# Cross-attention and mixture of experts on one core: expert outputs stored to two places per token, read back without a gather

## The chip, the cores and the metric

The kernel runs on one core of one Trainium2 chip. The metric is device time in microseconds (us) of one execution; lower is better. Engines are named as in the profile: PE is TensorE (matrix products; PEld its weight loads), DVE is VectorE, ACT is ScalarE, POOL is GpSimd, SP is SyncE, whose queue issues most of the transfers here. Memory off the core is called DRAM below.

## The reference

There are 128 x 128 = 16384 tokens of 256 features. `x` is the stream of tokens, `ctx` the context of the same shape.

```python
x = x + attention(layernorm(x), ctx, ctx)        # 16 heads of 16, softmax over the 128 keys of a batch
h = layernorm(x)
score = sigmoid(h @ gate_w + gate_b)             # 16 experts
values, experts = top_k(score, k=2)
values = values / sum(values)
moe = sum_k values[k] * mlp(h, experts[k])       # mlp: (silu(h @ wg) * (h @ wu)) @ wd, width 128
out = x + (h + mlp(h, shared) + moe)
```

The layer norms have no learned scale. All of it is fp32 but for the scores of the attention, which are built from pairs of fp16 halves.

## The kernel before

A **batch** is 128 tokens; there are 128 batches. Every engine has its own program, and the order of the work is the order in which that program is written; semaphores join the engines. The helper `for_all_steps` writes out the first two turns of a loop, then a loop on the chip whose turn holds 8 steps (4 in some loops), then the last steps. `i.before(n)` is the batch that entered the pipeline n steps earlier, and a step of an engine works on several batches of different age. With 8 steps to a turn, steps 16 to 119 of the 128 run in the loop, which makes 13 turns.

The program has three stages.

**Attention and routing** (one step a batch). Per step DVE takes the maxima of the scores, the statistics of two layer norms, the top two experts, and the row (`slot_int`) at which each of a token's two copies shall lie in the DRAM table `expert_in`, where every expert has a region of its own. POOL raises a variance to the power -0.5 for both norms (`norm_pow`, L474, instruction `mv`), adds a bias to `x` (`x_res`, L507), keeps a running count (`seen`, L514), and issues two indirect DMAs (`scatter`, L487) that store the normalised tokens `xn2` to the rows in `slot_int`, one for each of the two experts. A small addition without a use (`spare_pool`, L469) stands ahead of each of them. POOL's order in a step is: scatter of batch i-13, `x_res`, `mv` for the next batch, `seen`, `mv` for batch i-10. DVE's order has `xn`, which needs the first of these `mv`, ahead of `slot_int`.

Behind the last batch DVE makes tables from the counts: which expert each tile of 128 rows has and at which row it begins.

**Experts** (one step a tile, 272 tiles). SP loads a tile of `expert_in` (L419), PE turns it, multiplies it by the expert's gate and up weights (L1188), turns the product (L1193) and multiplies by the down weights (L1197); ACT and DVE work in between. DVE copies the result to `ye` (L971), and ACT's queue stores it to row after row of `expert_out` (L647). A tile that overlaps the one before it computes some rows twice. Meanwhile POOL works out, for all tokens, where in `expert_out` their two results lie (L526 to L534).

**Last stage** (one step a batch). POOL copies two row numbers (`gather_row`, L544) and issues two indirect DMAs that gather the two expert results of each token (L558). SP loads the stream (`x1_back`, L428) and stores the output (L432). ACT and PE recompute the norm and the shared expert, whose hidden product PE turns (L1216) and ACT copies (L663) ahead of the down product (L1212). DVE adds everything up, six instructions a batch (L982 to L1008), with first the gathered rows of expert 1 (`part`, L982), then those of expert 2 (`part2`, L992), then the shared expert (`total`, L1003).

All POOL instructions stand in one queue, in order:

```python
for k, (dst, signal) in enumerate(((first, first_in), (second, second_in))):
    g.indirect_dma_start(dst[i.slot4][:], None, ys_dram[:, :], bass.IndirectOffsetOnAxis(
        ap=gather_row[i.slot4][:, k:k + 1], axis=0)).then_inc(signal[i.slot4], 16)
```

Of the kernel before, what the change touches and what calls it, by code (L numbers as in the profile page):

```python
# [91 lines left out]
def xattn_moe_kernel(nc, x, ctx_t, wq_t, wq_b, wk_t, wk_b, wv_t, wv_b, wo_t, wo_b,  # L92
# [28 lines left out]
    TABLE_STEPS = 16  # L121
    STAIR_STEPS = 4
# [5 lines left out]
    ys_dram = nc.dram_tensor("expert_out", [TILES * P, D], fp32).ap()  # L128
# [3 lines left out]
    with ExitStack() as stack:  # L132
# [40 lines left out]
        slot_all = sb("slot_all", [P, BATCHES, TOP_K])  # L173
        expert_all = sb("expert_all", [P, BATCHES, TOP_K])

# [7 lines left out]
        spare_pool, spare_dve = two("spare_pool", [P, 1]), two("spare_dve", [P, 1])  # L183
# [32 lines left out]
        rank2 = two("rank2", [P, TOP_K, E])  # L216
        slot_int = [sb(f"slot_int{n}", [P, TOP_K], u32) for n in range(4)]
# [10 lines left out]
        edge = sb("edge", [P, 2, E + 1])  # L228
        jump = sb("jump", [P, 2, E + 1])
        out_shift = sb("out_shift", [P, E + 1])  # L230
        shift_part = sb("shift_part", [P, BATCHES * TOP_K])
        shifted = sb("shifted", [P, BATCHES * TOP_K])
# [12 lines left out]
        def carved(room, first, n, shape=(P, D)):  # L245
# [6 lines left out]
        tsh, gsh, hsh, hsh_t = (carved(v_room, 10 * D + 2 * n * I, 2, (P, I)) for n in range(4))  # L252

        out_row = sb("out_row", [P, BATCHES * TOP_K], u32)
        gather_row = [sb(f"gather_row{n}", [P, TOP_K], u32) for n in range(4)]

        first, second = carved(q_room[0], 0, 4), carved(q_room[0], 4 * D, 4)
        x1_back, both = carved(q_room[1], 0, 4), carved(q_room[1], 4 * D, 4)
        centred, xn3 = carved(k_room[0], 0, 2), carved(k_room[0], 2 * D, 2)
        xn3_t = carved(k_room[0], 4 * D, 2, (P, DC, P))  # L260
        total = carved(k_room[0], 6 * D, 2)
        part, part2 = carved(k_room[1], 0, 2), carved(k_room[1], 2 * D, 2)
        ye = carved(k_room[1], 4 * D, 2)
# [30 lines left out]
        stood = [sem(f"stood{n}") for n in range(2)]  # L294
        sent = [sem(f"sent{n}") for n in range(2)]
# [13 lines left out]
            negated counted packed_done table tables_turned tables_kept shift_done gate_done  # L309
            xe_turned xe_kept ge_made te_done ge_done he_done he_turned he_kept ye_made ye_done  # L310
            centred_done xn3_done both_done xn3_turned xn3_kept gsh_made tsh_done gsh_done hsh_done
            hsh_turned hsh_kept shared_made gather_row_done part_done part2_done
# [3 lines left out]
        ye_out, total_out = ([sem(f"{name}{n}") for n in range(2)] for name in ("ye_out", "total_out"))  # L316
        x1_in, first_in, second_in = (
            [sem(f"{name}{n}") for n in range(4)] for name in ("x1_in", "first_in", "second_in"))
# [18 lines left out]
        def _(sp):  # L337
# [36 lines left out]
            def fill(n):  # L374

                sp.wait_ge(consts, 2)
                for e in range(2 * E * n // FILLS, 2 * E * (n + 1) // FILLS):
# [30 lines left out]
            for n in range(2):  # L408
                sp.wait_ge(sent[n], 16 * BATCHES)
# [4 lines left out]
            def tile_step(i):  # L414
                if i.slot4 == 0:
                    first_rows[:] = read_registers(mybir.EngineType.SP, row_tab[0:1, bass.ds(i.number, 4)],
                                                   E * REGION - P)
                after(sp, S["xe_turned"], i.before(4))
                sp.dma_start(xe[i.slot4][:], xs_dram[bass.ds(first_rows[i.slot4], P), :]  # L419
                             ).then_inc(xe_in[i.slot4], 16)  # L420

            for_all_steps(sp, TILES, 0, tile_step, 4)


            def last_step(i):
                if i.exists():
                    after(sp, S["both_done"], i.before(4))
                    sp.dma_start(x1_back[i.slot4][:], rows(x1_dram, i)).then_inc(x1_in[i.slot4], 16)  # L428
                o = i.before(5)
                if o.exists():  # L430
                    after(sp, S["total_done"], o)
                    sp.dma_start(rows(out, o), total[o.slot][:]).then_inc(total_out[o.slot], 16)  # L432

            for_all_steps(sp, BATCHES, 5, last_step, 4)
            for n in range(2):
                sp.wait_ge(total_out[n], BATCHES // 2 * 16)
# [3 lines left out]
        def _(pool):  # L440
# [19 lines left out]
            g.memset(zeros[:], 0.0)  # L460
            g.memset(expert_row[:], 0.0)
# [3 lines left out]
            def stand(b, k):  # L465


                after(pool, stood[k], b.before(1))
                g.tensor_tensor(spare_pool[k][:], minus_half[:], minus_half[:], ALU.add).then_inc(stood[k], 1)  # L469
# [7 lines left out]
            def scatter_free(b, k):  # L477


                if k == 0 and isinstance(b.number, int) and b.number == 0:  # L480
                    pool.wait_ge(zeroed, 16 * E)
                after(pool, S["slot_done"], b)
                after(pool, sent[k], b.before(1), 16)

            def scatter(b, k):

                g.indirect_dma_start(  # L487
                    xs_dram[:, :], bass.IndirectOffsetOnAxis(ap=slot_int[b.slot4][:, k:k + 1], axis=0),
                    xn2[b.slot4][:], None).then_inc(sent[k], 16)
# [3 lines left out]
            def step(i):  # L493
# [28 lines left out]

            pool.wait_ge(S["table"], TABLE_STEPS + STAIR_STEPS)
            pool.wait_ge(S["slot_done"], BATCHES)
            slots = slot_all[:].rearrange("p b k -> p (b k)")
            g.tensor_copy(shifted[:], slots).then_inc(S["shift_done"], 1)  # L526
            for n in range(2 * E):
                at = (slice(None), n % 2, slice(n // 2, n // 2 + 1))
                pool.wait_ge(S["shift_done"], 2 * n + 1)
                g.tensor_scalar(shift_part[:], slots, edge[at], jump[at], ALU.is_ge, ALU.mult).then_inc(S["shift_done"], 1)  # L530
                pool.wait_ge(S["shift_done"], 2 * n + 2)
                g.tensor_tensor(shifted[:], shifted[:], shift_part[:], ALU.add).then_inc(S["shift_done"], 1)
            pool.wait_ge(S["shift_done"], 4 * E + 1)
            g.tensor_copy(out_row[:], shifted[:]).then_inc(S["shift_done"], 1)  # L534


            pool.wait_ge(S["shift_done"], 4 * E + 2)
            for n in range(2):
                pool.wait_ge(ye_out[n], TILES // 2 * 16)

            def rows_for_gather(b):
                landed(pool, first_in, b.before(4))
                landed(pool, second_in, b.before(4))
                g.tensor_copy(gather_row[b.slot4][:], out_row[:, bass.ds(b.number * TOP_K, TOP_K)]  # L544
                              ).then_inc(S["gather_row_done"], 1)

            rows_for_gather(Batch(0, 0, BATCHES, 4))

            def last_step(i):


                n = i.before(-1)
                after(pool, S["gather_row_done"], i)
                after(pool, S["part2_done"], i.before(4))
                if n.exists():
                    rows_for_gather(n)
# [708 lines left out]
```

## Time and profile before

| what | us |
|---|---|
| median of 3 runs | 2032.99 (2032.49 to 2033.86) |
| the profiled execution, its own time | 2031.66 |
| its span in the profile | 2029.8 |
| PE busy | 1809.9 (89% of the span) |
| DVE busy | 1570.1 (77%) |
| ACT busy | 1041.4 (51%) |
| POOL busy | 921.5 (45%) |

The span runs from the first to the last instruction of the profile. Some 1.9 us of the execution's own time lie outside it. Busy shares are means over the three stages, which have different limits; in order of time the stages end near 1167, 1682 and 2030 us.

### The profile page before, as it was taken

What the parts mean: (1) busy time and instruction counts of PE and PEld (TensorE: products, weight loads), DVE (VectorE), ACT (ScalarE), POOL (GpSimd) and SP (SyncE); (2) the same over time, 40 slices, a digit from 0 to 9 for tenths busy, and PEclk for the clock granted to TensorE, in tenths of its full rate; (3) what the DMA queues carried; (4) which work ended last, traced back from release to release, by engine and by line L of the source; (5) the groups of instructions that cost most, each with busy time, mean ns of one, the idle gap of its engine ahead of it and who ended that gap; (6) DMA issues with size and microseconds to landing.
All of it is one profiled execution on the core that took longest, in us unless ns stands there. A gap on an engine that the chain in (4) does not pass through costs nothing.

```text
span 2029.8 us, 67221 instructions
## 1 busy us (share of the span) xinstructions
PE 1809.9 (89%) x17573; PEld 1279.9 (63%) x17574; DVE 1570.1 (77%) x6269; ACT 1041.4 (51%) x2593; POOL 921.5 (45%) x1507
## 2 busy tenths in 40 slices
PE   4799999999999999999999679999999997777776
PEld 2466666666666666666666567777777775444444
DVE  3598988898898889888998765666666666777777
ACT  1365655555565555555665423333333336666665
POOL 2155555545555555555555574000000006888887
PEclk9899999999999999999999889999999999999999
DMA  7766666666666656666665234444444445666666
GB/s 228 215 177 182 180 172 175 181 180 178 174 186 174 175 174 185 173 172 183 180 188 152 71 114 141 143 145 142 145 141 146 140 150 164 198 197 197 197 196 181
DMA packets 255129, 344.51 MB, mean 170 GB/s; under 512 B 36387, under 2 KB 222116, under 8 KB 246692
## 3 DMA queue, kind: packets, MB, share of 16 engines
q1 hardware_dynamic: 191140, 238.53, 40.7%
q0 software_dynamic: 24576, 67.14, 11.6%
q10 hardware_dynamic: 39168, 35.67, 5.1%
q8 instruction: 141, 2.31, 0.5%
q14 instruction: 104, 0.85, 0.2%
HBM read 194.40 MB, written 146.80 MB: 168 GB/s over the span
## 4 chain that ended last, share of the span: by engine, by line
PE 53%; issue 22%; POOL 13%; DVE 7%; DMA 2%; SPq 1%; POOLq 1%; ACT 1%; DVEq 0%; ACTq 0%
PE b L1020 25%; PE ps_s L1020 18%; POOL q_room L558 5%; PE ps_s L1181 3%; DVE neg_max L749 3%; POOL expert_in L487 3%; PE b L1097 2%; PE b L1193 1%; POOL gather_row L544 1%; POOL mv L474 1%; POOL x_res L507 1%; PE b L1061 1%; PE ps_s L1092 1%; POOL spare_pool L469 1%; PE b L1083 1%
## 5 line engine op out<-in xcount | busy, mean ns | idle before, releaser
L749 DVE TENSOR_REDUCE neg_max<-ps_s 128x8 f32<-128x1024 f32 x256 | 300.3, 1214 | 45.7 <-PE ps_s L1020 43.3
L474 POOL TENSOR_TENSOR mv<-ve,minus_half 128x1 f32<-128x1 f32 x256 | 142.7, 557 | 410.6 <-DVE ve L723 410.6
L487 POOL DMA_INDIRECT expert_in<-xn,slot_int x256 | 259.0, 1012 | 77.7 <-issue 77.5
L1020 PE MATMUL ps_s<-eg_sb,v_room 128*128 x1088 | 285.9, 385 | 1.2 <-DVE v_room L966 0.8
L580 ACT ACTIVATE probs<-ps_s 128x1024 f32<-128x1024 f32 x256 | 248.1, 1021 | 70.3 <-PE ps_s L1020 70.3
L558 POOL DMA_INDIRECT q_room<-expert_out,gather_row x256 | 252.5, 987 | 59.4 <-issue 41.5
L544 POOL COPY gather_row<-out_row 128x2 uint32 (+1 forms) x128 | 28.8, 225 | 438.6 <-DMA expert_out<-k_room 438.0
L959 DVE COPY v_room<-b 128x128 f32<-128x128 f32 x272 | 79.3, 292 | 170.7 <-PE b L1193 170.4
L568 ACT ACTIVATE v_room<-ps_s 128x256 f32<-128x256 f32 x272 | 104.5, 384 | 200.7 <-PE ps_s L1181 200.4
L1020 PEld LDWEIGHTS ps_s<-eg_sb,v_room 128*128 128x128 f32 x1088 | 186.0, 191 | 23.9 <-issue 9.4
L1020 PE MATMUL b<-ed_sb,v_room 128*128 x544 | 165.6, 387 | 0.1
L1020 PE MATMUL b<-wo_sb,o_t 128*128 128x256 f32 x512 | 145.5, 407 | 1.1 <-ACT o_t L568 1.1
L643 ACT ACTIVATE v_room<-ps_s 128x128 f32<-128x128 f32 x272 | 75.6, 278 | 135.8 <-PE ps_s L1020 135.7
L1020 PE MATMUL ps_s<-gu_sb,k_room 128*128 128x256 f32 x512 | 143.3, 403 | 1.3 <-ACT k_room L568 1.3
L1020 PEld LDWEIGHTS b<-wv_sb,c_t 128*128 128x128 f32 x512 | 97.6, 191 | 68.2 <-issue 61.6
L1181 PE MATMUL ps_s<-ident,v_room 128*128 128x128 f32 x544 | 106.1, 277 | 38.1 <-issue 31.2
L1020 PE MATMUL b<-probs,v_room 128*32 128x128 f32 x4096 | 138.4, 276 | 1.2 <-ACT probs L580 1.2
L1020 PE MATMUL b<-wv_sb,c_t 128*128 128x256 f32 x512 | 131.6, 379 | 0.0
L1020 PE MATMUL b<-xn_t,wq_sb 128*128 128x512 f32 x256 | 128.8, 627 | 1.1 <-ACT xn_t L568 0.6
L1020 PE MATMUL b<-c_t,wk_sb 128*128 128x512 f32 x256 | 127.0, 619 | 2.4 <-DVE qk_lo L859 2.4
L568 ACT ACTIVATE max_t<-ps_s 128x128 bf16<-128x128 bf16 x128 | 35.5, 278 | 176.7 <-PE ps_s L1092 176.7
L859 DVE SCALAR_TENSOR_TENSOR qk_lo<-b,qk_bias,qk_hi 128x512 f16<-128x512 f32 x128 | 96.0, 750 | 35.3 <-ACT qk_hi L619 31.4
(167 smaller groups left out, 4158.7 us busy)
## 6 DMA issues: line engine op xcount, KB each, us to landing
v_room<-expert_in SPq DMA_DIRECT2D x272, 128.0 KB, 2.1
expert_out<-k_room ACTq DMA_DIRECT2D x272, 128.0 KB, 1.7
k_room<-halves SPq DMA_DIRECT2D x128, 256.0 KB, 4.0
q_room<-halves SPq DMA_DIRECT2D x128, 256.0 KB
halves<-qk_hi SPq DMA_DIRECT2D x192, 128.0 KB, 2.1
x_sb<-in_x SPq DMA_DIRECT2D x128, 128.0 KB, 4.1
c_t<-in_ctx_t SPq DMA_DIRECT2D x32, 512.0 KB, 5.5
halves<-qk_lo SPq DMA_DIRECT2D x128, 128.0 KB, 1.8
```

Source lines behind the costliest of these rows:

```text
L474: g.tensor_tensor(target[b.slot][:, 2:3], source[b.slot][:], minus_half[:], ALU.pow).then_inc(done, 1)
L487: g.indirect_dma_start(xs_dram[:, :], bass.IndirectOffsetOnAxis(ap=slot_int[b.slot4][:, k:k + 1], axis=0), xn2[b.slot4][:], None).then_inc ...
L544: g.tensor_copy(gather_row[b.slot4][:], out_row[:, bass.ds(b.number * TOP_K, TOP_K)]).then_inc(S["gather_row_done"], 1)
L558: g.indirect_dma_start(dst[i.slot4][:], None, ys_dram[:, :], bass.IndirectOffsetOnAxis(ap=gather_row[i.slot4][:, k:k + 1], axis=0)).then_i ...
L568: return a.activation(dst, src, ACT.Copy)
L580: a.activation(probs[s.slot][:, pair:pair + 2, :, :], ps_s[:, pair:pair + 2, :].rearrange("p r (c t) -> p r c t", c=HC), ACT.Exp, scale=DH ...
L643: a.activation(te[t.slot][:], pe_gu[t.slot][:, 0:I], ACT.Tanh, scale=0.5).then_inc(S["te_done"], 1)
L749: v.tensor_reduce(neg_max[s.slot][:, pair:pair + 2, :], ps_s[:, pair:pair + 2, :].rearrange("p r (c t) -> p r c t", c=HC), axis=AX.X, op=A ...
L859: v.scalar_tensor_tensor(qk_lo[kind][:], ps_proj, qk_bias[:, kind:kind + 1], qk_hi[kind][:], ALU.add, ALU.subtract).then_inc(S["lo_done"], 1)
L959: v.tensor_copy(he_t[h.slot][:], pe_h[h.slot]).then_inc(S["he_kept"], 1)
L1020: return t.matmul(dst, left, right, start=first, stop=last, skip_group_check=shared)
L1181: m = t_(pe_xe[i.slot][:, c, :], xe[i.slot4][:, c * P:(c + 1) * P], ident[:])
```

## The change

- In attention POOL now issues four indirect DMAs a batch: each of the two stores of `xn2` is followed by one that stores, at the same row numbers, a 4-byte **place**: the number 2 x token + k, into a new DRAM table `place` with one entry for each row of `expert_in`. One `spare_pool` is left instead of two. A small addition (`number_places`) counts the places on. The four transfers of a batch share a semaphore, two of which are used in turn; the scatter of a batch waits for that of two batches earlier, where it waited for the one before.
- In the expert stage SP loads, beside each tile, its 128 places (`dest_row`). DVE replaces those of rows computed twice by rows set aside (`dest`). POOL stores each `ye` by an indirect DMA to the rows of `expert_out` in `dest`; ACT's queue stores nothing. `ye` has four buffers instead of two. POOL's computation of rows and its gathers are gone.
- Ahead of it, DVE's chain of tables has two more links, eight small operations for the old rows are gone, and PE spreads a column of `repeated` over a bank.
- In the last stage the two results of a token lie side by side, so SP loads both for a batch with one plain DMA (`pair`, 2 KB to a partition) when all expert stores have landed; the first load of the stream waits for that too. `x1_back` has 8 buffers, `pair` 4, `total` 4. The loops of SP, ACT and DVE have 8 steps to a turn. PE multiplies with the shared weights as the stationary side, in four products of 128 columns instead of two of 256, so the hidden product comes out turned; PE's turning and ACT's copy of it are gone.

```diff
+    place_dram = nc.dram_tensor("place", [E * REGION, 1], i32).ap()
...
+            def scatter(b):
+
+                if isinstance(b.number, int) and b.number == 0:
                     pool.wait_ge(zeroed, 16 * E)
+                    pool.wait_ge(unplaced, 16)
                 after(pool, S["slot_done"], b)
...
+                after(pool, S["placed"], b)
+                landed(pool, sent, b.before(2), 64)
+                stand(b)
+                for k in range(TOP_K):
+                    row = bass.IndirectOffsetOnAxis(ap=slot_int[b.slot4][:, k:k + 1], axis=0)
+                    g.indirect_dma_start(xs_dram[:, :], row, xn2[b.slot4][:], None).then_inc(sent[b.slot], 16)
+                    g.indirect_dma_start(place_dram[:, :], row, place[b.slot4][:, k:k + 1], None).then_inc(sent[b.slot], 16)
+
+            def number_places(b):
+
+                g.tensor_scalar(place[b.slot4][:], place[b.slot4][:], float(4 * TOP_K * P), None,
+                                ALU.add).then_inc(S["placed"], 1)
...
-                for m in range(2):
-                    if q.exists():
-                        scatter_free(q, m)
-                        stand(q, m)
-                        scatter(q, m)
+                if q.exists():
+                    scatter(q)
+                if k.exists():
+                    number_places(k)
                 if r.exists():
...
+            def tile_step(i):
+                after(pool, S["ye_done"], i)
+                after(pool, S["dest_done"], i)
+                after(pool, stood_y, i.before(1))
+                g.tensor_tensor(spare_y[:], minus_half[:], minus_half[:], ALU.add).then_inc(stood_y, 1)
+                g.indirect_dma_start(
+                    ys_dram[:, :], bass.IndirectOffsetOnAxis(ap=dest[i.slot8][:, 0:1], axis=0),
+                    ye[i.slot4][:], None).then_inc(ye_out[i.slot4], 16)
...
+                sp.dma_start(dest_row[i.slot8][:], place_dram[bass.ds(first_rows[i.slot4], P), :]
+                             ).then_inc(dest_in[i.slot8], 16)
...
+            for n in range(4):
+                sp.wait_ge(ye_out[n], TILES // 4 * 16)
...
+                    after(sp, S["both_done"], i.before(8))
+                    sp.dma_start(x1_back[i.slot8][:], rows(x1_dram, i)).then_inc(x1_in[i.slot8], 16)
+                if j.exists():
+                    after(sp, S["part2_done"], j.before(4))
+                    sp.dma_start(pair[j.slot4], ys_dram[bass.ds(j.number * (TOP_K * P), TOP_K * P), :].rearrange(
+                        "(p k) d -> p k d", k=TOP_K)).then_inc(pair_in[j.slot4], 16)
...
+                if i.exists():
+                    landed(dve, dest_in, i)
+                    landed(dve, ye_out, i.before(8))
+                    v.tensor_tensor(dest[i.slot8][:], dest_row[i.slot8][:], aside[:, bass.ds(i.number, 1)],
+                                    ALU.max).then_inc(S["dest_done"], 1)
...
+                    for half in range(2):
+                        for c in range(DC):
+                            m = mm(pe_gu[t.slot][:, half * P:(half + 1) * P], gu_sb[:, c, half * I:(half + 1) * I],
+                                   xn3_t[t.slot][:, c, :], c == 0, c == DC - 1)
```

POOL in the attention loop, one step before the change (`spare_pool` is the addition without a use, a DMA row is an indirect store, `mv` the power for a norm):

```order
L469 TENSOR_TENSOR spare_pool<-minus_half 128x1
L487 DMA expert_in<-xn_1,slot_int 262144x256
L469 TENSOR_TENSOR spare_pool<-minus_half 128x1
L487 DMA expert_in<-xn_1,slot_int 262144x256
L507 TENSOR_TENSOR x_res<-x_sb,attn_bias 128x256
L47 REGISTER_ALU
L474 TENSOR_TENSOR mv<-ve,minus_half 128x1
L514 TENSOR_TENSOR seen<-seen,chosen_bf 128x16
```

The same step of POOL after the change:

```order
L486 TENSOR_TENSOR spare_pool<-minus_half 128x1
L505 DMA expert_in<-xn_1,slot_int 262144x256
L506 DMA place<-place,slot_int 262144x1
L505 DMA expert_in<-xn_1,slot_int 262144x256
L506 DMA place<-place,slot_int 262144x1
L510 TENSOR_SCALAR place<-place 128x2
L528 TENSOR_TENSOR x_res<-x_sb,attn_bias 128x256
L47 REGISTER_ALU
L491 TENSOR_TENSOR mv<-ve,minus_half 128x1
L535 TENSOR_TENSOR seen<-seen,chosen_bf 128x16
```

Between `spare_pool` and `x_res` there are now two more indirect stores and an addition, and one `spare_pool` less.

PE in the last stage before the change, one step (`sd_sb` and `gu_sb` are the shared expert's weights, `ident` marks a turning):

```order
L1020 MATMUL b<-sd_sb,v_room 128x256 [waits total_done,hsh_kept]
L1216 MATMUL b<-ident,v_room 128x128 [waits hsh_kept,hsh_done]
L1020 MATMUL ps_s<-gu_sb,k_room 128x256 [waits hsh_done,xn3_kept]
L1020 MATMUL ps_s<-gu_sb,k_room 128x256
L1227 MATMUL ps_s<-ident,k_room 128x128 [waits xn3_kept,xn3_done]
```

The same step of PE after the change:

```order
L1002 MATMUL b<-sd_sb,v_room 128x256 [waits total_done,hsh_done]
L1002 MATMUL ps_s<-k_room,gu_sb 128x128 [waits hsh_done,xn3_kept]
L1002 MATMUL ps_s<-k_room,gu_sb 128x128 x3
L1210 MATMUL ps_s<-ident,k_room 128x128 [waits xn3_kept,xn3_done]
L1210 MATMUL ps_s<-ident,k_room 128x128
```

The turning L1216 is gone, and four products of 128 columns stand where two of 256 stood.

## Rows read from the trace of the kernel before

**Rows 1.** Busy us (instructions) of each engine in stretches; then clock, DMA share, GB/s.

```profile
60.00:1020.00 960.00, 920.24 (x12108) 632.57 (x12112) 846.88 (x3717) 555.74 (x1215) 485.49 (x866) 0.99 0.63 179
...
1720.00:2020.00 300.00, 232.95 (x1020) 147.07 (x1020) 231.13 (x679) 191.44 (x564) 247.34 (x339) 1.00 0.67 197
```

**Rows 2.** The page's chain that ended last, shares of the span by engine.

```profile
PE 53%; issue 22%; POOL 13%; DVE 7%; DMA 2%; SPq 1%; POOLq 1%; ACT 1%; DVEq 0%; ACTq 0%
```

**Rows 3.** Timeline of POOL, attention: start, duration, instruction, idle before it and releaser.

```profile
703.18 0.57 POOL L474 TENSOR_TENSOR mv<-ve,minus_half 128x1 f32<-128x1 f32 x1 [1.97 <-DVE ve L723]
...
705.45 0.19 POOL L469 TENSOR_TENSOR spare_pool<-minus_half 128x1 f32<-128x1 f32 x1 [0.50 <-DVE slot_int L831]
706.13 1.04 POOL L487 DMA_INDIRECT expert_in<-xn,slot_int  x1 [0.49 <-issue]
...
707.57 0.99 POOL L487 DMA_INDIRECT expert_in<-xn,slot_int  x1 [0.16 <-issue]
708.58 0.74 POOL L507 TENSOR_TENSOR x_res<-x_sb,attn_bias 128x256 f32<-128x256 f32 x1
711.55 0.57 POOL L474 TENSOR_TENSOR mv<-ve,minus_half 128x1 f32<-128x1 f32 x1 [2.23 <-DVE ve L723]
...
713.82 0.19 POOL L469 TENSOR_TENSOR spare_pool<-minus_half 128x1 f32<-128x1 f32 x1 [0.50 <-DVE slot_int L831]
```

**Rows 4.** Timeline of POOL, the step at the turn of the loop.

```profile
755.41 0.57 POOL L474 TENSOR_TENSOR mv<-ve,minus_half 128x1 f32<-128x1 f32 x1 [4.65 <-DVE ve L723]
```

**Rows 5.** Timeline of POOL in the last stage, four batches.

```profile
1798.91 0.19 POOL L544 COPY gather_row<-out_row 128x2 uint32 x1
...
1800.53 0.95 POOL L558 DMA_INDIRECT q_room<-expert_out,gather_row  x1 [0.30 <-issue]
...
1809.63 0.19 POOL L544 COPY gather_row<-out_row 128x2 uint32 x1
```

**Rows 6.** The scatters of attention from 60 to 1020 us: ns, least, median, most.

```profile
L487 POOL DMA_INDIRECT expert_in<-xn,slot_int x214: 985/1016/1224, 103.2 to 1016.2; - x107
```

**Rows 7.** Timeline of POOL behind the last batches of attention.

```profile
1154.12 0.19 POOL L469 TENSOR_TENSOR spare_pool<-minus_half 128x1 f32<-128x1 f32 x1 [0.23 <-DVE slot_int L831]
...
1164.54 0.23 POOL L514 TENSOR_TENSOR seen<-seen,chosen_bf 128x16 bf16<-128x16 bf16 x1
```

**Rows 8.** Waits in total: who waited for whom, us, times, longest.

```profile
POOL gather_row L544 <- DMA expert_out<-k_room: 438.0, 1, 438.0
...
DVE v_room L959 <- PE b L1193: 170.4, 265, 2.0
```

**Rows 9.** Timeline of DVE from the last expert tile to the end.

```profile
1681.21 0.42 DVE L971 COPY k_room<-b 128x256 f32<-128x256 f32 x1 [0.56 <-DMA expert_out<-k_room]
...
1690.32 0.48 DVE L982 SCALAR_TENSOR_TENSOR k_room<-q_room,kept 128x256 f32<-128x256 f32 x1
...
1694.68 0.47 DVE L982 SCALAR_TENSOR_TENSOR k_room<-q_room,kept 128x256 f32<-128x256 f32 x1
...
1696.54 0.47 DVE L982 SCALAR_TENSOR_TENSOR k_room<-q_room,kept 128x256 f32<-128x256 f32 x1
...
2026.68 0.48 DVE L992 SCALAR_TENSOR_TENSOR k_room<-q_room,kept,k_room 128x256 f32<-128x256 f32 x1 [0.74 <-DMA q_room<-expert_out,gather_row]
```

**Rows 10.** Timeline of PE: router products of attention, gate and up products of the last stage.

```profile
703.32 0.60 PE L1020 MATMUL b<-router_sb,xn_t 128*128 128x16 f32 x4
...
1691.67 1.13 PE L1020 MATMUL ps_s<-gu_sb,k_room 128*128 128x256 f32 x4
...
1693.54 1.13 PE L1020 MATMUL ps_s<-gu_sb,k_room 128*128 128x256 f32 x4
```

**Rows 11.** Timeline of ACT, the first batch of the last stage.

```profile
1682.11 0.51 ACT L658 ACTIVATE k_room<-q_room,kept 128x256 f32<-128x256 f32 x1 [3.70 <-DVE k_room L971]
```

**Rows 12.** DMA issues: queue, count, KB each, median us from issue to landing.

```profile
v_room<-expert_in SPq DMA_DIRECT2D x272, 128.0 KB, 2.1
...
expert_in<-xn,slot_int POOLq DMA_INDIRECT x256, 4.5
```

More of the change, by code:

```diff
@@ L171, in xattn_moe_kernel @@
         region_start = sb("region_start", [P, E])
-        slot_all = sb("slot_all", [P, BATCHES, TOP_K])
-        expert_all = sb("expert_all", [P, BATCHES, TOP_K])
+        place = [sb(f"place{n}", [P, TOP_K], i32) for n in range(4)]
+        nowhere = sb("nowhere", [E, P], i32)
         kept = sb("kept", [P, BATCHES, 4])
@@ L463, in _, with stand @@
             pool.wait_ge(consts, 2)
-            def stand(b, k):
-                after(pool, stood[k], b.before(1))
-                g.tensor_tensor(spare_pool[k][:], minus_half[:], minus_half[:], ALU.add).then_inc(stood[k], 1)
+            def stand(b):
+                after(pool, stood, b.before(1))
+                g.tensor_tensor(spare_pool[:], minus_half[:], minus_half[:], ALU.add).then_inc(stood, 1)
             def norm_pow(b, source, target, ready, free, done):
@@ L533, in _ @@
[L533 to L556, printed above, removed]
-                for k, (dst, signal) in enumerate(((first, first_in), (second, second_in))):
-                    g.indirect_dma_start(dst[i.slot4][:], None, ys_dram[:, :], bass.IndirectOffsetOnAxis(
-                        ap=gather_row[i.slot4][:, k:k + 1], axis=0)).then_inc(signal[i.slot4], 16)
@@ L827, in step @@
                     after(dve, S["slotf_done"], k)
-                    for m in range(2):
-                        after(dve, sent[m], k.before(4), 16)
-                    stand(k.slot)
-                    v.tensor_copy(slot_int[k.slot4][:], slot_all[:, bass.ds(k.number, 1), :].rearrange("p a b -> p (a b)")
+                    landed(dve, sent, k.before(4), 64)
+                    v.tensor_copy(slot_int[k.slot4][:], slot_f[k.slot][:]
                                   ).then_inc(S["slot_done"], 1)
@@ L837, in step @@
                 if w.exists():
-                    for m in range(2):
-                        after(dve, sent[m], w.before(4), 16)
+                    landed(dve, sent, w.before(4), 64)
                     normalise(w, x1, xn2, mv2, S["rstd2_done"], S["xn2_done"])
@@ L988, in last_step @@
                 if d.exists():
-                    landed(dve, second_in, d)
                     after(dve, S["part_done"], d)
                     after(dve, S["total_done"], d.before(2))
-                    v.scalar_tensor_tensor(part2[d.slot][:], second[d.slot4][:], of_batch(d, 1), part[d.slot][:],
+                    v.scalar_tensor_tensor(part2[d.slot][:], pair[d.slot4][:, 1, :], of_batch(d, 1), part[d.slot][:],
                                            ALU.mult, ALU.add).then_inc(S["part2_done"], 1)
@@ L1163, in _ @@
             pe.wait_ge(w_in2, 2 * E * 16)
+            for c in range(TC):
+                m = mm(b4[:, c * P:(c + 1) * P], repeated_rep[:, c, :], ident[:])
+            m.then_inc(S["repeated_spread"], 1)
             pe.wait_ge(S["tables_kept"], 2)
```

164 lines of the change are left out of this document (69 added, 95 removed).

## The prediction

> **What bounds the kernel now.** I read the stretches first, then the chain of waits, then the timeline of one engine at a time, and the reader should see that POOL, busy less than half of the time, is what the change turns on twice. In the steady part of attention PE is busy 920 of 960 us and DVE 847, so these two set the pace and POOL (485) is far from full; in the steady part of the last stage the order is reversed, POOL 247 of 300 us and PE and DVE 233 and 231 [rows 1]. The chain says the same over the whole span: PE 53%, POOL 13% [rows 2], the latter being the last stage.
>
> *Attention.* POOL and DVE form a ring: `slot_int` (DVE) releases the scatters, behind them in POOL's queue stands `x_res`, then `mv`, which DVE's `xn` needs, and behind `xn` comes the next `slot_int`. In the step shown the ring's period is 713.82 - 705.45 = 8.37 us, and in it POOL sat idle 2.23 us ahead of `mv`, waiting for DVE; in the step before it was 1.97 [rows 3]. So the ring alone would need 8.37 - 2.23 = 6.14 us, and POOL has about 2.1 us to give away in a normal step. In the one step of eight in which the loop turns it has 4.65 [rows 4].
>
> *Last stage.* POOL copies and issues two gathers, one batch every (1809.63 - 1798.91) / 4 = 2.68 us [rows 5]. DVE and PE can go faster: while the first gathers were still ahead, DVE went from one `part` to the next in 1.86 us, and PE from one gate and up product to the next in 1.87 us [rows 9, 10].
>
> *Experts.* DVE waits 170.4 us in 265 waits on PE, 0.64 each, and POOL is free for 438 us in a row [rows 8]; PE sets the pace.
>
> **The change, part by part.** The sum is made against the profiled execution, 2031.66 us, which lies 1.3 below the median of the runs.
>
> *1. Place stores in attention.* Two indirect stores, 91 normal steps in the loop (13 turns of 7). Their price is the unknown. No store of 4 bytes a row is in the trace. From below: as little as a small POOL operation with the gap ahead of it, 0.19 + 0.16 [rows 3], if the time went with bytes. From above: the slowest of the 214 scatters, 1.22 [rows 6], with the 0.30 that a second DMA behind another pays [rows 5], 1.52. I take 0.98 + 0.30 = 1.28: a store of 128 rows has as many rows to go through as a scatter, whatever their length, and the second scatter takes 0.99 and a gather, which runs the other way, 0.95 [rows 3, 5]. Nothing makes the stores a gain. So from the end of the first scatter at 707.17, POOL needs 3 x 1.28 + 0.03 until it is free, and `number_places` at 0.20 (the copy of the same size is 0.19 [rows 5]) with a gap of 0.03: 4.10 us until `x_res`, where it was 708.58 - 707.17 = 1.41 [rows 3]. That is 2.69 more, less 0.05 for the empty operation that DVE no longer has ahead of `slot_int`. The ring then needs 6.14 + 2.64 = 8.78 us. The idle 2.1 is used up and 0.54 stays in every normal step: 91 x 0.54 = **+49 us**. What is queued behind the stores is `x_res` and `mv`; DVE waits for `mv`, and in the next step PE waits for DVE's maxima. In the step at the turn, 4.65 covers 2.64. The four transfers themselves are off the path: the wait is for two batches earlier, over 16 us, and a scatter lands in 4.5 [rows 12].
>
> *2. The end of attention.* Here steps are short, and POOL's order becomes the pace: from the scatter at 1154.12 to the last `seen` at 1164.54, 10.4 us [rows 7], stand three scatters, which now cost 2.69 more each; the tables wait for that `seen`. **+8 us**, with two more links of DVE's chain in it. Bounds: 0 and 12.
>
> *3. Experts.* DVE gets one operation on 128 x 1 a tile, about 0.2 (POOL's spare of that size is 0.19 [rows 3]), inside its 0.64 of waiting [rows 8]. POOL's work a tile is spare, gap and store, 0.19 + 0.49 + 1.04 = 1.72 at most [rows 3], and from the last `seen` to the end of the last copy are 1681.63 - 1164.54 = 517 us for 272 of them, 1.90 each with the tables [rows 7, 9]; were that cover gone, each 0.1 us a tile would cost 27 us. ACT's issue work goes, but ACT is not waited for. SP's place load goes out four tiles ahead. **+2**, startup and the first tile included; ends 0 and 15.
>
> *4. Start of the last stage.* Before, the first batch of the stream was there, and ACT began at 1682.11, behind DVE's last copy [rows 11]. Now POOL stores the last tile (0.68 from spare to issue [rows 3], 4.5 to land [rows 12]), then SP loads the stream (2.1, by the tile load of the same size [rows 12]): 7.3 us after the copy, which ends at 1681.63 [rows 9], where ACT began 0.5 after it. So all of it begins 6.8 later, and the first `part` moves from 1690.32 [rows 9] to 1697.1.
>
> *5. The last stage itself.* The gathers and copies of POOL go, 2.68 a batch. What is late next is the pair of loops that ran at 1.86 (DVE) and 1.87 (PE with ACT). PE's eight short passes (four products of two) should take what four long ones did: four passes of 16 columns, all weight load, took 0.60, so eight take 1.2 at most against 1.13 [rows 10]. Transfers: 0.67 of the DMA engines over 2.68 us is 1.80 us a batch at today's sizes [rows 1, 5], below the loops even if larger rows gained nothing. I take **1.99**: two loops of nearly one length that wait on each other, a loop turn now and then. Ends 1.86 and 2.30. The end: 1697.1 + 127 x 1.99 + 3.9 = 1953.7, where 3.9 is `part` and the rest behind it (0.8 from `part` to `part2`, then 2029.8 - 2026.68 [rows 9]). That is **-76 us**.
>
> Sum: +49 + 8 + 2 - 76 = -17, so 2031.66 - 17 = 2014.7, and 2016 beside the median. Attention gives back most of what the last stage gains.
>
> **A rule that speaks against it.** DVE is busy 88% of attention, and yet the scatters there took 1.016 us in the median, 1.224 at most [rows 1, 6], against 0.95 for a gather in the last stage [rows 5]: POOL's stores are hardly held up by DVE. The Trainium skill, SBUF — State Buffer, section "SBUF: two separate sides", warns that a DMA issued from GpSimd is starved while DVE runs an operation in a two-port mode, since its descriptors can't be written; its example goes from 0.62 to 3.1 us. By that figure the two new stores would cost 3.1 each, and my estimate from it would be 182 x (3.1 - 1.28) = 331 us more than the sum above. The trace shows no such store among 214, so the sum goes by the rows.
>
> **The rivals.** (a) The forecast: 2016, own range 2002 to 2028.
> (b) Place stores cheap enough to fit the idle time: at 0.99 with the gap ahead the ring needs no more than before, and term 1 is near nothing: 2016 - 49 = 1967. For it: a 4-byte row is far less to move. Against it: the length of POOL's part is likely that of its rows, not their bytes.
> (c) Slower: the place stores are held up on POOL. Each 0.1 us of their price is 182 x 0.1 = 18 us, so from 1.28 + 17 / 182 = 1.37 on the gain is gone; at the upper bound 1.52 it is +44, 2060. For it: some scatters did take 1.22, the long ones were under DVE's load, and now four stand in a row. Against it: median 1.016. (The rule of the Trainium skill above would be this rival, and far beyond it.)
> (d) The last stage doesn't run free: loads late or loops out of step, 2.30 a batch, +39: 2055. For it: one SP queue issues three loads and stores a batch, each behind a wait. Against it: `pair` is asked for four batches ahead.
>
> **How the numbers follow.** About 0.2% (4 us) is what a measurement of this kernel can tell from no change. Chances: (a) 0.43, (b) 0.20, (c) 0.20, (d) 0.07, and 0.10 for a price near 1.37, where nothing is left to see. Faster by over 0.2% 0.63, within 0.10, slower 0.27. The range goes from 1975, which leaves out half of (b), to 2060, (c) at its bound.
>
> **What the profile after would show.** Step 1: in attention `mv` idle before it near zero in seven of eight steps, steps of 8.8 us, place stores at about 1 us with 0.30 ahead; with steps still near 8.3 it is wrong. Step 2: tables some 8 us later than attention's lengthening. Step 3: an expert stage as long as before. Step 4: 7 us between the last copy and the stream. Step 5: 2.0 us a batch, DVE idle hardly at all. The forecast fails above all by the price of a place store, next by the pace of the last stage.

## The result and the profile after

The changed kernel takes 2085.85 us (median of 4 runs, 2081.98 to 2103.22) where the kernel before takes 2033.36 (4 runs, 2032.49 to 2033.86): a ratio of 1.0272, 95% interval 1.0248 to 1.0297. It is slower by 52 us; the forecast was 2016, faster by 17. The profiled execution took 2081.98 us, with a span of 2079.8.

First the place of the loss. The last `seen` closes attention; before it began at 1164.54 [rows 7].

```profile
L535 POOL TENSOR_TENSOR seen<-seen,chosen_bf x128: 202/203/217, 102.5 to 1289.4; 128x16 bf16<-128x16 bf16 x128
```

That is 124.9 us later. From there to the end of DVE's last copy it is 520.1 us (before 517.1), and from that copy to the end of the span 270.3 (before 348.2). So +124.9 + 3.0 - 77.9 = +50.0, the difference of the two spans. The last stage brought what was promised; attention lost more than twice the 57 us that were allowed for it.

The stretches of the changed kernel, attention and last stage, in the columns of [rows 1]:

```profile
60.00:1140.00 1080.00, 980.05 (x12454) 674.50 (x12454) 854.82 (x3602) 572.63 (x1249) 716.05 (x1112) 0.95 0.71 163
1830.00:2060.00 230.00, 221.24 (x1387) 168.62 (x1386) 223.72 (x693) 181.41 (x461) 0.00 (x0) 1.00 0.90 263
```

In the last stage POOL has nothing left to do and PE and DVE are busy 96% and 97%. In attention POOL is not full either, 716 of 1080 us, so a busier POOL is not the answer. Two other columns moved: the DMA engines are busy 0.71 of the time where it was 0.63, and yet move 163 GB/s instead of 179; and PE's granted clock is 0.95 instead of 0.99. The transfers take longer, and PE runs part of the time at the lower level.

SP's queue shows which. The attention scores are built from pairs of fp16 halves (`qk_hi`, `qk_lo`). SP stores the halves of K or Q to DRAM, waits until they have landed and loads them back in another layout. Its waits in the kernel before, 200 to 1000 us (engine, line, what it waited for: total, times, longest):

```profile
SPq L399 <- DVE x L770: 290.7, 93, 5.1
SPq L370 <- DMA halves<-qk_hi: 89.2, 47, 3.5
SPq L370 <- DMA halves<-qk_lo: 62.9, 46, 2.2
```

and in the changed kernel:

```profile
SPq L369 <- DMA halves<-qk_hi: 209.8, 42, 10.2
SPq L369 <- DMA halves<-qk_lo: 201.1, 39, 7.6
SPq L400 <- DVE x L755: 29.7, 21, 2.7
```

Before, SP waited mostly for DVE's `x`, work that was not finished yet, and 1.6 us a time for a store of halves. Now it waits 5.1 us a time for these stores, up to 10.2, and is hardly ever early enough to wait for `x`. What PE waited for between 107 and 1100 us, in the changed kernel:

```profile
PE ps_s L1002 <- DMA q_room<-halves: 35.9, 14, 5.3
PE ps_s L1002 <- issue: 34.8, 9, 6.3
```

In the kernel before, the first of these rows doesn't exist in that window and the second is 19.3 us in 12 times, 2.0 at most.

One such place, around the turn of the loop at 590 us: SP's queue, then PE's (start, duration, instruction, the idle time before it and what ended it).

```profile
579.69 0.42 SPq L366 DMA_DIRECT2D halves<-qk_hi  x1
580.16 0.45 SPq L366 DMA_DIRECT2D halves<-qk_lo  x1
586.24 2.24 SPq L369 DMA_DIRECT2D q_room<-halves  x2
...
586.72 1.03 PE L1002 MATMUL b<-wv_sb,c_t 128*128 128x256 f32 x4
592.36 1.04 PE L1002 MATMUL ps_s<-k_room,q_room 64*128 64x128 f16 x16 [4.61 <-DMA q_room<-halves]
593.33 0.69 PE L1043 MATMUL b<-ident,o_sb 128*128 128x128 f32 x2
593.95 1.94 PE L1002 MATMUL b<-probs,v_room 128*32 128x128 f32 x32
```

The stores issued at 579.7 and 580.2 landed at 586.24; only then could the load go out, and PE stood 4.61 us. The wait costs twice. The four stretches around it, in the columns of [rows 1]:

```profile
579.00:587.50 8.50, 8.24 (x111) 5.69 (x109) 7.44 (x32) 5.00 (x12) 6.45 (x10) 1.00 0.61 151
587.50:592.00 4.50, 0.25 (x2) 0.00 (x0) 1.01 (x3) 0.65 (x3) 3.27 (x4) 0.92 0.70 174
592.00:598.00 6.00, 5.64 (x56) 4.17 (x57) 2.71 (x4) 0.98 (x2) 1.63 (x3) 0.50 0.60 192
598.00:604.00 6.00, 5.99 (x73) 4.00 (x71) 4.97 (x29) 4.07 (x9) 2.88 (x6) 0.99 0.77 197
```

After the idle stretch PE is granted 0.50, the level of 1.2 GHz, for the next 6 us: the 32 products with `probs` take 1.94 us, and 1.08 at the other level.

Which transfers are slow? The trace records the packets of the DMA engines. These are the 8 KB packets on queue q1, the reads of the halves by their number (64 to a batch), between 60 and 1100 us of the one profiled execution of each kernel:

```
                 8 KB reads   median   longest   over 1500 ns
before                 7789      547      1275              0
changed                7080      578      5321            992
```

The median hardly moves; one in seven takes 1.5 to 5.3 us. (Over the whole of attention, the same 8192 reads in either kernel, it is 1097 against 0.) Packets of 1 KB, the stores of the halves among them, have such a tail too: the longest takes 3.7 us, 0.98 before. The slow reads stand behind the place stores. By the time from the last place packet that began before the read to the read's start, for the 6656 reads that have one ahead of them:

```
us since a place packet   0-0.25  0.25-0.5  0.5-1  1-1.5  1.5-2   2-3   3-5   5-20
reads                        709       319    500    375    300  1147  2415    891
share over 1500 ns          0.23      0.45   0.55   0.58   0.21  0.06  0.02   0.00
```

So 864 of the 992 begin within 2 us of a place packet. A place packet itself (32 bytes, eight places) takes 15 ns in the median. It looks free, and the next reads pay for it. The stores of `xn2` stand at the same point of a step, before and after, so that these times alone don't show which of the two stores is to blame; the experiments do.

### The profile page after: what moved, and what is told of

Read it like the earlier page. It is cut to its first block and busy times, and to the rows that moved or that the text cites. A ratio compares the mean times of both kernels' runs of the same rounds, so it can differ in the third digit from the quotient of the medians.

```text
span 2079.8 us, 67914 instructions
## 1 busy us (share of the span) xinstructions
PE 1828.9 (88%) x17963; PEld 1328.5 (64%) x17964; DVE 1558.1 (75%) x6280; ACT 1025.8 (49%) x2465; POOL 1148.3 (55%) x1864
## 5 line engine op out<-in xcount | busy, mean ns | idle before, releaser
L549 POOL DMA_INDIRECT expert_out<-k_room,dest x272 | 269.4, 991 | 46.9 <-POOL spare_y L548 38.9
L506 POOL DMA_INDIRECT place<-place,slot_int x256 | 245.2, 958 | 85.0 <-issue 85.0
L491 POOL TENSOR_TENSOR mv<-ve,minus_half 128x1 f32<-128x1 f32 x256 | 142.7, 557 | 229.3 <-DVE ve L708 227.4
L1002 PE MATMUL ps_s<-k_room,q_room 64*128 64x128 f16 x2048 | 86.1, 227 | 114.1 <-DMA q_room<-halves 76.0
L1002 PEld LDWEIGHTS ps_s<-k_room,q_room 64*128 64x128 f16 x2048 | 62.2, 99 | 157.9 <-issue 153.2
L1002 PE MATMUL b<-wo_sb,o_t 128*128 128x256 f32 x512 | 157.7, 434 | 2.5 <-ACT o_t L560 2.3
L1002 PE MATMUL b<-probs,v_room 128*32 128x128 f32 x4096 | 153.9, 296 | 4.5 <-ACT v_room L560 3.2
L1002 PEld LDWEIGHTS ps_s<-k_room,gu_sb 128*128 128x128 f32 x1024 | 127.7, 193 | 46.4 <-ACT k_room L560 44.8
L1002 PE MATMUL ps_s<-k_room,gu_sb 128*128 128x128 f32 x1024 | 147.2, 287 | 4.8 <-ACT k_room L560 1.1
L1002 PEld LDWEIGHTS b<-probs,v_room 128*32 128x32 f32 x4096 | 114.7, 117 | 30.5 <-issue 27.5
L548 POOL TENSOR_TENSOR spare_y<-minus_half 128x1 f32<-128x1 f32 x272 | 50.0, 184 | 150.6 <-DVE k_room L954 128.0
```

The source lines that it names most:

```text
L491: g.tensor_tensor(target[b.slot][:, 2:3], source[b.slot][:], minus_half[:], ALU.pow).then_inc(done, 1)
L506: g.indirect_dma_start(place_dram[:, :], row, place[b.slot4][:, k:k + 1], None).then_inc(sent[b.slot], 16)
L548: g.tensor_tensor(spare_y[:], minus_half[:], minus_half[:], ALU.add).then_inc(stood_y, 1)
L549: g.indirect_dma_start(ys_dram[:, :], bass.IndirectOffsetOnAxis(ap=dest[i.slot8][:, 0:1], axis=0), ye[i.slot4][:], None).then_inc(ye_out[i ...
L1002: return t.matmul(dst, left, right, start=first, stop=last, skip_group_check=shared)
```

## The experiments

Theory 1 was that a write of 4 B to DRAM is costly because it is small. Theory 2 (the prediction's rival (c), widened): POOL's two additional stores with their semaphores cost, whatever they write. Theory 3: the places of one expert lie 4 B apart, so that the 8 rows or so that a store sends to an expert (128 rows, 16 experts) go into the same few bytes of DRAM, and these writes get into each other's way. Theories 4 and 5 came later.

**Another size or distance.** Three kernels, all else as in the changed one. Rows of 512 B in the place table, written whole:

```diff
-    place_dram = nc.dram_tensor("place", [E * REGION, 1], i32).ap()
+    place_dram = nc.dram_tensor("place", [E * REGION, 128], i32).ap()
...
-  g.indirect_dma_start(place_dram[:, :], row, place[b.slot4][:, k:k + 1], None)
+  g.indirect_dma_start(place_dram[:, :], row, place_rows[b.slot4][:, k, :], None)
```

> The place table is given rows of 512 B, of which the place is the first word, and a place store writes the whole row: as many instructions on POOL, as many transfers and the same semaphores, but no write of 4 B. Theory 1 (writes of 4 B to DRAM hold up the reads and the completions of other transfers for some 2 us, so that the halves of K and Q come late): no 8 KB read of the halves over 1.5 us (992 of 7080 in the changed kernel, none before), PE's wait for q_room<-halves back from 76 us to about 20, last step of seen at 1175 to 1215 instead of 1289, and 2000 to 2025 us. Theory 2 (the two additional instructions and their semaphores on POOL hold up what is behind them, whatever they write): 2080 to 2095, steps as in the changed kernel. Theory 3 (neighbouring places of one expert fall into the same few bytes of DRAM and are written one after another): as theory 1 here.

The same with 16 words, 64 B:

> Rows of 64 B in the place table, written whole; all else as in the changed kernel. Theory 1, if 64 B are as bad as 4 B: 2075 to 2095 us and again some 1000 reads of 8 KB over 1.5 us; if writes of 64 B are harmless: 2000 to 2025. Theory 2: 2080 to 2095. Theory 3 (neighbours share bytes): 2000 to 2025, as no two rows share 64 B any more.

And 4 B again, 512 B apart; DVE makes a second index:

```diff
+    APART = 128
+    place_dram = nc.dram_tensor("place", [E * REGION * APART, 1], i32).ap()
...
+  v.tensor_scalar_mul(slot_far[k.slot4][:], slot_f[k.slot][:], float(APART))
...
+  far = bass.IndirectOffsetOnAxis(ap=slot_far[b.slot4][:, k:k + 1], axis=0)
+  g.indirect_dma_start(place_dram[:, :], far, place[b.slot4][:, k:k + 1], None)
```

> Places of 4 B again, but each 512 B from the next, so that none shares its surroundings with another; DVE makes the index times 128 in one more small operation a step. Theory 1 (size of the write alone counts): 2075 to 2100 us, reads of 8 KB over 1.5 us as many as in the changed kernel. Theory 2: 2080 to 2100. Theory 3 (neighbours share bytes): 2000 to 2030 and no such reads.

Measured: 2003.56 us for 512 B rows (ratio to runs of the kernel before beside it 0.9862, 0.9834 to 0.9890), 1996.84 for 64 B rows (0.9823, 0.9794 to 0.9852), 2022.16 for 4 B at 512 B (0.9937, 0.9917 to 0.9956). No 8 KB read over 1.5 us in any of the three; PE's wait for the halves is 22.6 us with 512 B rows, as expected. The time with 64 B rows is under the 2000 to 2025 expected. The last `seen`, with rows of 512 B and with places 512 B apart:

```profile
L536 POOL TENSOR_TENSOR seen<-seen,chosen_bf x128: 202/203/218, 110.5 to 1213.6; 128x16 bf16<-128x16 bf16 x128
```

```profile
L538 POOL TENSOR_TENSOR seen<-seen,chosen_bf x128: 202/203/256, 112.5 to 1233.4; 128x16 bf16<-128x16 bf16 x128
```

A place store of 512 B rows takes POOL as long as one of 4 B:

```profile
L507 POOL DMA_INDIRECT place<-place,slot_int x256: 954/958/970, 114.4 to 1218.2; - x128
```

So theory 2 falls: as many stores of the same length on POOL, the same semaphores, and the loss is gone. Theory 1 falls too, since writes of 4 B that lie apart leave no read over 1.5 us and no loss. Theory 3 stands.

**How far apart.** The same kernel with APART at 16, 4, 2 and, as a control for DVE's additional operation, 1.

> Places of 4 B, each 64 B from the next; otherwise as with 512 B between them, where no 8 KB read took over 1.5 us. Neighbours share a unit of 64 B or less: 2015 to 2030 us and no such read. They share a larger one, or the sixteen regions, now 1 MB apart instead of 8 MB, fall on the same part of the memory: 2050 to 2100 us and several hundred such reads. The size of the write alone is already excluded by the run with 512 B between them.

> Places of 4 B, each 16 B from the next, so that four neighbours share 64 B and two share 32 B, where eight to sixteen do in the changed kernel. Neighbours share a unit of 32 or 64 B: 2030 to 2080 us, 8 KB reads over 1.5 us fewer than the changed kernel's 992 but at least 100. They share 16 B or less, or touch exactly: 2015 to 2030 us and no such read.

> Places of 4 B, 8 B apart, so that pairs share 16 B and the regions lie 128 KB apart. If what neighbours share is 8 B or less: 2000 to 2020 us as with 16 B between them. If they share 16 B, two to each: 2020 to 2080 us and some hundred reads over 1.5 us. If the pitch of the regions counts, and needs more than 128 KB: 2080 to 2110.

> The control of the runs with places apart: the same additional DVE operation for the place's own index, but times 1, so that the places lie 4 B apart as in the changed kernel. If the distance cures (theory 3, or the regions' pitch of 64 KB): 2080 to 2115 us and some 1000 reads of 8 KB over 1.5 us. If the additional operation had only shifted the stores against the reads (theory 4): 2000 to 2025 us and none.

The control also answers theory 4, that the operation on DVE had only shifted the stores against the reads. Theory 5 blames the regions' pitch; for it the table is dense and only the pitch is changed:

```diff
+    PAD = 1024
+    place_dram = nc.dram_tensor("place", [E * (REGION + PAD), 1], i32).ap()
...
+  v.scalar_tensor_tensor(slot_far[k.slot4][:], expert_f[k.slot][:], float(PAD), slot_f[k.slot][:],
+                         ALU.mult, ALU.add)
```

> Places 4 B apart again, touching each other, but the regions of the sixteen experts 68 KB apart in place of 64 KB, with the additional DVE operation making the index. Theory 3 (neighbours collide): 2080 to 2115 us, as many reads of 8 KB over 1.5 us as the control. Theory 5 (sixteen regions at a pitch of 64 KB fall on one part of the memory): 2000 to 2030 us and none.

And rows of 16 B written whole, which touch each other, with no operation on DVE:

> Rows of 16 B in the place table, written whole, so that neighbouring writes touch each other again, but their starts lie 16 B apart. If it counts how many writes of a store fall into the same stretch of memory, as the runs with 4, 8 and 16 B between places have it (890, 204 and 2 reads over 1.5 us): fewer than 30 such reads and 1995 to 2010 us. If it counts whether neighbouring writes touch: several hundred such reads and 2060 to 2100 us.

Everything together (reads of 8 KB between 60 and 1100 us):

```
bytes written, bytes from    median us, ratio to before     reads over   longest
one place to the next                                       1500 ns           ns
4, 4   changed kernel        2085.85  1.0272 (1.0248-1.0297)  992 of 7080   5321
4, 4   control               2104.18  1.0357 (1.0334-1.0380)  890 of 6921   5131
4, 4   regions 68 KB apart   2096.68  1.0306 (1.0285-1.0327)  810 of 6912   4859
4, 8                         2014.93  0.9902 (0.9878-0.9925)  204 of 7424   3482
4, 16                        2006.49  0.9867 (0.9852-0.9882)    2 of 7552   1655
4, 64                        2009.74  0.9876 (0.9861-0.9891)    0 of 7365   1420
4, 512                       2022.16  0.9937 (0.9917-0.9956)    0 of 7408   1252
16, 16                       1995.54  0.9814 (0.9797-0.9830)    9 of 7616   1802
64, 64                       1996.84  0.9823 (0.9794-0.9852)    0 of 7566   1205
512, 512                     2003.56  0.9862 (0.9834-0.9890)    0 of 7552   1340
```

The slow reads go with the distance from one place to the next, and by degrees: 890 slow reads at 4 B, 204 at 8, 2 at 16. That neighbours touch is no harm (16 B rows), nor is it that only 4 bytes are written (4 B at 16 B). The operation on DVE is no cure (the control), nor is a pitch of the regions that is off 64 KB by 4 KB. The run at 16 B was to tell a shared unit of 32 or 64 B (at least 100 slow reads) from one of 16 B or less (none); 2 slow reads leave the second. 8 B is in between: its 204 slow reads fit a shared unit of 16 B, its 2014.93 us fit the other expectation (2000 to 2020, for 8 B or less), so neither held whole. The times at 16 B and 64 B, 2006.49 and 2009.74, are under the 2015 to 2030 expected. At 8 B the slow reads still show in SP's waits:

```profile
SPq L402 <- DVE x L758: 159.1, 78, 5.7
SPq L371 <- DMA halves<-qk_lo: 136.6, 44, 5.5
SPq L371 <- DMA halves<-qk_hi: 132.2, 43, 6.1
```

With 16 B rows they are back near those of before:

```profile
SPq L401 <- DVE x L756: 255.6, 87, 7.0
SPq L370 <- DMA halves<-qk_hi: 102.1, 46, 3.3
SPq L370 <- DMA halves<-qk_lo: 90.0, 44, 3.7
```

Why 4 B at 512 B is 12 to 16 us slower than at 64 or 16 B isn't settled: the first `seen` there comes at 112.5 us instead of 101.7 or 104.6, and the last at 1233.4 instead of 1226.5 or 1209.8, without slow reads in any.

**The place stores alone.** The kernel before with the place stores added and nothing else of the change:

```diff
                     xn2[b.slot4][:], None).then_inc(sent[k], 16)
+                g.indirect_dma_start(
+                    place_dram[:, :], bass.IndirectOffsetOnAxis(ap=slot_int[b.slot4][:, k:k + 1], axis=0),
+                    place_rows[b.slot4][:, k, :], None).then_inc(sent[k], 16)
```

> The kernel before with nothing but the place stores added: behind each of its two stores of a batch on POOL one indirect store of 4 B per row to a table of 4 B entries, counted on the same semaphore; nothing reads the table, and the numbers in it are not counted up. Everything else of the change is left out. Theory 3 (neighbouring places collide in memory and hold up the reads of the halves): seen ends 100 to 150 us later than before's 1164.5, 2130 to 2185 us in all, several hundred 8 KB reads over 1.5 us. Theory 2 (the loss comes with the rest of the change, four transfers to a semaphore and the wait for the batch before last): only POOL's time is added, 2070 to 2095 us, and no such reads.

It takes 2174.83 us (1.0693, 1.0676 to 1.0709); 899 of 6925 reads are over 1.5 us, and the last `seen` is 138 us later than before:

```profile
L521 POOL TENSOR_TENSOR seen<-seen,chosen_bf x128: 204/205/233, 101.0 to 1302.8; 128x16 bf16<-128x16 bf16 x128
```

So these stores alone bring the slow reads and a loss of this size, without the rest of the change.

**A version that beats both.** Rows of 64 B, and then of 16 B, with the places counted up by ScalarE as floats, so that POOL loses one operation of its ring:

```diff
-  g.tensor_scalar(place[b.slot4][:], place[b.slot4][:], float(4 * TOP_K * P), None,
-                  ALU.add).then_inc(S["placed"], 1)
+  a.activation(place[f.slot4][:], place[f.slot4][:], ACT.Identity, bias=place_step[:, 0:1]
+               ).then_inc(S["placed"], 1)
```

> Rows of 64 B in the place table as in the faster run, and the places are counted up by ScalarE (one activation of 128x2) instead of POOL, as floats. POOL's ring loses 0.22 us and the 0.08 around it in each step. If the POOL and DVE ring sets the steps of 8.57 us on average there: steps of 8.3 to 8.4, last seen at 1180 to 1195 instead of 1208, 1968 to 1985 us. If PE sets them already: 1990 to 2000 us. If ScalarE's additional activation comes ahead of a copy that PE waits for: 2000 to 2020 us.

> The version with rows of 64 B and the places counted up on ScalarE, with rows of 16 B instead: a quarter of the bytes per place store. If 64 B rows still cost the other transfers something: 1975 to 1983 us. If not: 1983 to 1990, the same as with 64 B. If touching writes collide: 2050 to 2090.

Measured: 1985.58 us (0.9761, 0.9748 to 0.9774) and 1985.45 (0.9757, 0.9741 to 0.9772), the fastest here, 48 to 49 us below the kernel before. With 64 B rows that is just outside the 1968 to 1985 expected if the ring alone set the steps, and the last `seen`, at 1197.1, is outside its 1180 to 1195; 16 B rows came out as expected. From one `seen` to the next, in a turn around 700 us with 64 B rows, they are 8.46, 8.65, 8.48, 8.66, 8.34, 8.24 and 8.36 us, where without this edit two were 8.25 and five 8.59 to 8.83. So POOL's ring did set some of the longer steps, and something else, which was not looked for, holds others at 8.65. Rows of 64 B cost no more than rows of 16 B.

## Why the prediction was wrong, point by point

The failed step stands at the end of part 1: "The four transfers themselves are off the path: the wait is for two batches earlier, over 16 us, and a scatter lands in 4.5". It asks only who waits for these transfers, and about that it is right: POOL's waits for them come to 0.3 us in all. It puts at nothing what they do to the transfers beside them, which was worth some 84 us. Two of the four write 128 places each into a table where neighbours lie 4 B apart, and the reads and stores of the halves slow down behind them; these are on the path, through SP's queue. None of the rivals was this one. Rival (c), 2060, came nearest in sign and size, for a reason that the runs exclude: no place store was held up on POOL, the longest took 0.971 us.

The kernel with 16 B rows is the changed kernel all but without this collision (9 slow reads), so the forecast's other terms can be read from it (us, against the profiled execution before):

```
                                      forecast   changed   16 B rows
attention, to the last seen             + 57      +124.9      + 40.5
  a normal step of the quiet ones      + 0.54     + 0.28      + 0.28
  a step at the turn                        0     + 3.4       - 0.2
experts, to DVE's last copy             +  2      +  3.0      +  0.4
last copy to the end of the span        - 76      - 77.9      - 77.6
sum                                     - 17      + 50.0      - 36.7
```

**Price of a place store: right.** 0.958 us and a gap of 0.30 to 0.33, 1.26 to 1.29, where 1.28 was taken:

```profile
L506 POOL DMA_INDIRECT place<-place,slot_int x256: 954/958/971, 106.5 to 1294.1; - x128
```

The Trainium skill's rule that was weighed against it (SBUF — State Buffer, "SBUF: two separate sides") would have shown here as some stores of about 3 us; the longest of 256 took 0.971, with DVE busy 79% of the stretch.

**The ring in a normal step: mis-sized.** 8.78 us was forecast. Among 84 steps of twelve turns that are not at the turn, those up to 9.2 us (76 in the changed kernel, 81 with 16 B rows, 83 before) are 8.58 in the mean, in both, against 8.305 before: +0.28, not +0.54. With 16 B rows five of the seven steps of a turn are 8.59 to 8.83, near the forecast, and two stay at 8.25. The forecast's own figures also disagree: 8.78 less the 8.37 of the step shown is 0.41 and not 0.54, which would have made 37 us of the 49; the idle time is 2.1 in one place and 2.23 in the other. POOL still stood idle ahead of `mv` for 227.4 us in 147 times (410.6 in 246 before), so the ring is not the pace in every step, and the sign named for step 1, idle near zero in seven of eight, did not appear.

**The step at the turn: right without the collision, wrong with it.** The 4.65 us of slack [rows 4] did cover POOL's part: 10.60 us with 16 B rows, 10.76 before. In the changed kernel these twelve steps are 14.18 in the mean. There PE meets the late halves, and its waits for nothing that the profile shows are longer too (the issue row above). That these are waits for instructions is a guess: the packets of the instruction queue, 16 KB each, rose from 1158 to 1273 ns in the mean, 2955 at most.

**What the collision adds up to.** From the changed kernel to 16 B rows it is 124.9 - 40.5 = 84 us. Up to the last `seen` PE executes the same 13960 instructions in both, in the columns of [rows 1], changed kernel and 16 B rows:

```profile
0.00:1289.44 1289.44, 1112.09 (x13960) 763.42 (x13961) 972.84 (x4109) 645.27 (x1409) 824.51 (x1314) 0.94 0.68 160
0.00:1205.04 1205.04, 1079.28 (x13960) 739.74 (x13961) 973.84 (x4109) 647.07 (x1409) 826.90 (x1314) 0.98 0.61 171
```

PE is busy 33 us longer for the same instructions, at a granted clock of 0.94 instead of 0.98, and idle 177.4 us instead of 125.8, 52 more. The idle time is that of the waits: for the halves 76.0 us against 21.9 (the first load alone), +54; issue 34.8 against 18.8, +16; and for DVE's `max_parts` 20.8 against 38.3, -17.

**The end of attention.** +8 was forecast for the last three scatters, which took 10.4 us from 1154.12 to the last `seen`. The same stretch takes 18.0 us with 16 B rows (1187.04 to 1205.04) and 17.9 in the changed kernel (1271.52 to 1289.44): about +7.5, so this term was right even there. The batches between the twelve turns and this stretch had no term: everything behind the turns is +10.1 with 16 B rows and +30.3 in the changed kernel, with two steps of 18.84 and 17.72 us.

**Experts** +3.0 for +2. **Start of the last stage:** ACT begins 6.2 us after DVE's last copy, 7.3 forecast. **The last stage itself:** the 128 `part` begin as forecast,

```profile
L965 DVE SCALAR_TENSOR_TENSOR k_room<-q_room,kept,v_room x128: 471/476/485, 1824.3 to 2076.1; 128x256 f32<-128x256 f32 x128
```

which is (2076.1 - 1824.3) / 127 = 1.98 us a batch, for 1.99.

What is shown: places 4 B apart make the slow reads and places 16 B apart don't, most slow reads come within 2 us behind place packets, SP and PE wait for the halves that are late, and without them the change is worth 1.9%. What is not shown: whether it is the distance between places alone, since the pitch of the regions grew with it (64 KB at 4 B, 256 KB at 16 B); the run with 68 KB excludes an effect of the exact pitch, and a dense table with regions 256 KB apart was not run. Nor is it shown in which part the crowding writes hold up the others (the memory or the DMA engines), or why the reads suffer so much more than POOL's own stores (one of 6720 packets of 4 KB over 1.5 us).

## What to carry to other kernels

When a change adds small transfers, ask not only who waits for them but which transfers on the path share the DMA engines and the memory with them. A scatter of single words into a dense table is cheap where it is issued and expensive for its neighbours; giving every word 16 bytes cost nothing here and turned 2.7% slower into 1.9% faster. A DMA share that rises while GB/s fall is the sign to look at the packets, by their tail and not by their median.

## What the runs showed of the hardware that was not expected

Writes of 4 B in a dense table made one 8 KB read in seven take 1.5 to 5.3 us, at 8 B one in 36 over 1.5 us, at 16 B 2 of 7552. The Trainium skill, DMA: Bandwidth & Descriptors, "Specifications", says that transfers below 512 B fall short of line rate and that the engine then reads, modifies and writes. No run here shows whether it does so with the places; the size alone did little to the other transfers, as with 4 B at a distance of 16 B and more the longest read took 1.25 to 1.66 us, 1.28 in the kernel before. The Trainium skill, DMA: Bandwidth & Descriptors, "Latency and other measured facts", reports copies that slow down when the rows of the partitions lie a large power of two apart (103 GB/s at 4 MiB), and that 4 KiB of padding restores (214). Here 4 KB of padding, regions 68 KB apart instead of 64 KB, left 810 slow reads and a ratio of 1.0306, so padding was no cure.

An indirect store of 128 rows takes POOL 0.96 us for rows of 4, 64 and 512 B alike. And a wait of 4.6 us on PE was followed by 6 us at a granted clock of 0.50, so that this late load cost more than half as much again as its wait (the products from the scores to the transposes took 5.32 us, 592.36 to 597.68, and 2.90 at the other level, 579.16 to 582.06).
